# A routed FFN in 39 blocks of 128 rows, three under way at a time, in place of 23 blocks of 256

## The edit

Blocks have 128 rows, and there are 39 of them instead of 23. The units (block, slice) are put in order of 8 x block + 3 x slice, so that three blocks are under way, each a third of the way apart. A unit holds one slice of 512 columns of d_ff (32 up matmuls with 128 columns moving, 8 down matmuls with 512). Down follows one unit behind up instead of two. Three blocks' outputs take six PSUM banks; the two banks left are shared in turns by the up results and the flips. GELU runs as four activations of 128 columns. A slice's next gather waits for the down of the unit that used it, and then has 8 units until the next block uses it.

```diff
-TB = 256
+TB = 128
 NB = 2 * TPC // TB + NEXP - 1
 NSL = DFF // FS
-NU = 2 * NSL
+UNITS = sorted(((b, s) for b in range(NB) for s in range(NSL)), key=lambda u: (8 * u[0] + 3 * u[1], u[0]))
+UNO = {u: n for n, u in enumerate(UNITS)}
+NUN = len(UNITS)
+FLIP_AT = {UNO[(b, 0)] - 3: b for b in range(1, NB)}
...
-    ps_y = psum(stk_D, "ps_y", [128, 2, 1024])
-    ps_h = [psum(stk_D, f"ps_h{i}", [128, 2, TB]) for i in range(3)]
-    ps_x = stk_D.enter_context(nc.psum_tensor("ps_x", [128, 8, 128], BF16))
+    ps_y = psum(stk_D, "ps_y", [128, 3, 1024])
+    ps_h = [psum(stk_D, f"ps_h{i}", [128, 4, TB]) for i in range(2)]
...
+        def turn(i):
+            if i >= 2:
+                what, m = AT_TURN[i - 2]
+                if what == "f":
+                    t.wait_ge(s_xte, m + 1)
+                else:
+                    t.wait_ge(s_gel, m + 1)
...
+        def up(n):
+            b, k = UNITS[n]
+            t.wait_ge(s_wld[k], 16 * (b + 2))
+            if k == 0:
+                t.wait_ge(s_xte, b + 1)
+            turn(TURN_U[n])
+            for c in range(4):
                 for dc in range(8):
-                    mm = t.matmul(ps_h[n % 3][:, c, :], Wsl[:, wsl(s), FS * dc + 128 * j:FS * dc + 128 * (j + 1)],
-                                  xT[:, b % 2, dc, :], start=(dc == 0 and c == 0), stop=(dc == 7 and c == 1))
+                    mm = t.matmul(ps_h[TURN_U[n] % 2][:, c, :], Wsl[:, wsl(k), FS * dc + 128 * c:FS * dc + 128 * (c + 1)],
+                                  xT[:, b % RXT, dc, :], start=(dc == 0 and c == 0), stop=(dc == 7 and c == 3))
             mm.then_inc(s_u, 1)
...
+        def down(n):
+            b, k = UNITS[n]
+            t.wait_ge(s_gel, n + 1)
+            if k == 0 and b >= 3:
+                t.wait_ge(s_ye, b - 2)
+            for dh in range(2):
+                for c in range(4):
+                    mm = t.matmul(ps_y[:, b % 3, 512 * dh:512 * (dh + 1)], hs[:, n % 3, c, :],
+                                  Wsl[:, wsl(k), 8 * FS + D * c + 512 * dh:8 * FS + D * c + 512 * (dh + 1)],
+                                  start=(k == 0 and c == 0), stop=(k == NSL - 1 and c == 3))
+            mm.then_inc(s_dn, 1)
...
+        flip(0)
+        for n in range(NUN):
+            if n in FLIP_AT:
+                flip(FLIP_AT[n])
+            up(n)
+            if n >= 1:
+                down(n - 1)
+        down(NUN - 1)
...
+            if b + 1 < NB:
+                g.wait_ge(s_dn, n + 1)
+                weights(b + 1, k)
```

More of the change, by code:

```diff
@@ L21 @@
 NEXP, DFF = 8, 4096
-TB = 256
+TB = 128
 NB = 2 * TPC // TB + NEXP - 1
 FS = 512
+RXT, RB1 = 4, 5
 NSL = DFF // FS
-NU = 2 * NSL
+UNITS = sorted(((b, s) for b in range(NB) for s in range(NSL)), key=lambda u: (8 * u[0] + 3 * u[1], u[0]))
+UNO = {u: n for n, u in enumerate(UNITS)}
+NUN = len(UNITS)
+FLIP_AT = {UNO[(b, 0)] - 3: b for b in range(1, NB)}
+TURN_F, TURN_U = {0: 0}, {}
+for _n in range(NUN):
+    if _n in FLIP_AT:
+        TURN_F[FLIP_AT[_n]] = len(TURN_F) + len(TURN_U)
+    TURN_U[_n] = len(TURN_F) + len(TURN_U)
+AT_TURN = {t: ("f", b) for b, t in TURN_F.items()}
+AT_TURN.update({t: ("u", n) for n, t in TURN_U.items()})
 FAR = 1.0e6
@@ L126, in build_nc @@
     s_xg = [sem("s_xg0"), sem("s_xg1")]
-    s_b1g = [sem("s_b1g0"), sem("s_b1g1")]
-    s_xtr, s_xte, s_u, s_gel, s_v, s_yb, s_ye = (
-        sem(n) for n in ("s_xtr", "s_xte", "s_u", "s_gel", "s_v", "s_yb", "s_ye"))
+    s_b1g = [sem(f"s_b1g{i}") for i in range(RB1)]
+    s_xtr, s_xte, s_u, s_gel, s_dn, s_ye = (
+        sem(n) for n in ("s_xtr", "s_xte", "s_u", "s_gel", "s_dn", "s_ye"))
     s_yst = [sem("s_yst0"), sem("s_yst1")]
@@ L150, in build_nc @@
     widx = sb(P, "widx", [128, NB, NSL], U32)
-    xidx = sb(P, "xidx", [128, NB, 2], U32)
+    xidx = sb(P, "xidx", [128, NB], U32)
     bidx = sb(P, "bidx", [128, NB], U32)
@@ L159, in build_nc @@
     K_E, K_E8, K_E2048, K_P, K_B = cst[:, 0:8], cst[:, 8:16], cst[:, 16:24], cst[:, 24:25], cst[:, 32:32 + NB]
-    K_SP, K_HP, K_ONE, K_THR = cst[:, 56:64], cst[:, 64:66], cst[:, 72:80], cst[:, 128:192]
+    K_SP, K_ONE, K_THR = cst[:, 80:88], cst[:, 88:96], cst[:, 128:256]
     def stc(c):
@@ L193, in build_nc @@
     Mb = sb(stk_D, "Mb", [128, NCH * NEXP], BF16)
[L194 to L197, removed]
+    xg = sb(stk_D, "xg", [128, 2, D], BF16)
+    b1g = sb(stk_D, "b1g", [128, RB1, DFF // 128], F32)
     stk_R = ExitStack()
@@ L201, in build_nc @@
     tb = sb(stk_R, "tb", [128, 8, 192], F32)
+    rb = sb(stk_R, "rb", [128, 4, 512], F32)
     stk_R.close()
-    yo = sb(stk_D, "yo", [128, 2, 2, D], F32)
+    xT = sb(stk_D, "xT", [128, RXT, 8, TB], BF16)
+    hs = sb(stk_D, "hs", [128, 3, 4, TB], BF16)
+    yo = sb(stk_D, "yo", [128, 2, D], F32)
+    sb(stk_D, "pad", [128, 1952], F32)
     stk_E = ExitStack()
@@ L342, in pe, with flip @@
         mm.then_inc(s_wtr, 1)
[L345 to L349, removed]
+        def turn(i):
[5 more added lines that the diff above has]
+                    t.wait_ge(s_gel, m + 1)
+        def flip(b):
+            t.wait_ge(s_xg[b % 2], 16 * (b // 2 + 1))
+            turn(TURN_F[b])
+            bank = ps_h[TURN_F[b] % 2][:].rearrange("p c t -> p (c t)").bitcast(BF16)
@@ L350, in flip @@
             for dc in range(8):
-                mm = t.transpose(ps_x[:, dc, :], xg[:, b % 2, half, 128 * dc:128 * (dc + 1)], I_b[:])
+                mm = t.transpose(bank[:, 128 * dc:128 * (dc + 1)], xg[:, b % 2, 128 * dc:128 * (dc + 1)], I_b[:])
             mm.then_inc(s_xtr, 1)
[L354 to L357, removed]
+        def up(n):
+            b, k = UNITS[n]
+            t.wait_ge(s_wld[k], 16 * (b + 2))
@@ L367, in up @@
             mm.then_inc(s_u, 1)
[L369 to L384, removed]
@@ L386, in pe @@
-        t.wait_ge(s_wT, 2)
[L387 to L401, removed]
+        def down(n):
[9 more added lines that the diff above has]
+            mm.then_inc(s_dn, 1)
@@ L406, in pe @@
             if i < 2:
-                t.wait_ge(s_ye, 4 * (NB - 1) + 2 * i + 2)
+                t.wait_ge(s_ye, NB)
             else:
@@ L580, in dve @@
         jb, nn = tb[:, 5, 32:32 + NB], tb[:, 6, 32:32 + NB]
[L581 to L586, removed]
+        big = rb[:, 0, 0:128].rearrange("p (e j) -> p e j", j=16)
+        g2 = rb[:, 1, 0:NB * 8].rearrange("p (b e) -> p b e", e=8)
+        ohb = rb[:, 2, 0:NB * 8].rearrange("p (b e) -> p b e", e=8)
+        v.tensor_tensor(out=big, in0=nt.unsqueeze(2).to_broadcast([128, 8, 16]),
+                        in1=K_THR.rearrange("p (e j) -> p e j", j=16), op=ALU.is_gt)
         v.drain()
@@ L621, in dve @@
         v.drain()
[L623 to L630, removed]
+        xr = tb[:, 7, 64:64 + NB]
+        v.scalar_tensor_tensor(out=xr, in0=jb, scalar=K_P, in1=nn, op0=ALU.add, op1=ALU.min)
+        v.drain()
+        v.scalar_tensor_tensor(out=xr, in0=eb, scalar=float(TPC), in1=xr, op0=ALU.mult, op1=ALU.add)
+        v.drain()
+        v.tensor_copy(out=xidx[:], in_=xr)
+        br = tb[:, 5, 128:128 + NB]
         v.tensor_scalar(out=br, in0=eb, scalar1=128.0, scalar2=K_P, op0=ALU.mult, op1=ALU.add)
@@ L633, in dve @@
         v.tensor_copy(out=bidx[:], in_=br)
-        same = tb[:, 6, 64:64 + NB]
+        same = tb[:, 6, 128:128 + NB]
         v.tensor_tensor(out=same[:, 1:NB], in0=eb[:, 1:NB], in1=eb[:, 0:NB - 1], op=ALU.is_equal)
@@ L650, in dve @@
         v.tensor_tensor(out=wgt[:], in0=TMP, in1=EQ, op=ALU.add)
-        off = tb[:, 1, 64:72]
+        off = tb[:, 1, 128:136]
         v.scalar_tensor_tensor(out=off, in0=ba, scalar=float(TB), in1=K_E2048, op0=ALU.mult, op1=ALU.subtract)
@@ L656, in dve @@
             v.drain()
-            v.tensor_reduce(out=tb[:, 2, 64:64 + NCH], in_=TMP, axis=AX.X, op=ALU.add)
+            v.tensor_reduce(out=tb[:, 2, 128:128 + NCH], in_=TMP, axis=AX.X, op=ALU.add)
             v.drain()
-            v.tensor_tensor(out=tb[:, 6 + k, 0:NCH], in0=tb[:, 6 + k, 0:NCH], in1=tb[:, 2, 64:64 + NCH], op=ALU.add)
+            v.tensor_tensor(out=tb[:, 6 + k, 0:NCH], in0=tb[:, 6 + k, 0:NCH], in1=tb[:, 2, 128:128 + NCH], op=ALU.add)
             v.drain()
@@ L664, in dve, with yrows, flipped @@
             v.tensor_copy(out=wT_b[:, 1024 * g:1024 * (g + 1)], in_=ps_y[0:NEXP, g, :]).then_inc(s_wT, 1)
[L667 to L687, removed]
+        def yrows(b):
+            v.wait_ge(s_dn, UNO[(b, NSL - 1)] + 1)
+            if b >= 2:
+                v.wait_ge(s_yst[b % 2], 16 * (b // 2))
+            v.tensor_copy(out=yo[:, b % 2, :], in_=ps_y[:, b % 3, :]).then_inc(s_ye, 1)
+        def flipped(b):
+            v.wait_ge(s_xtr, b + 1)
+            if b >= RXT:
+                v.wait_ge(s_u, UNO[(b - RXT, NSL - 1)] + 1)
+            v.tensor_copy(out=xT[:, b % RXT].rearrange("p c t -> p (c t)"),
+                          in_=ps_h[TURN_F[b] % 2][:].rearrange("p c t -> p (c t)").bitcast(BF16)).then_inc(s_xte, 1)
+        flipped(0)
+        for n in range(NUN):
+            if n in FLIP_AT:
+                flipped(FLIP_AT[n])
```

(65 more changed lines are left out.)

## The computation

```python
x = _layernorm(x + _L0_attn_ref(x, w_qkv))
gate_probs = softmax(einsum('bsd,de->bse', x, Wg) + bg)
topk_probs, topk_idx = top_k(gate_probs, 2)
topk_probs = topk_probs / sum(topk_probs, -1, keepdims=True)
weights = einsum('bske,bsk->bse', onehot(topk_idx), topk_probs)
h = gelu(einsum('bsd,edf->bsef', x, W1) + b1)      # 1024 -> 4096, 8 experts
y = einsum('bsef,efd->bsed', h, W2) + b2           # 4096 -> 1024
x = _layernorm(x + einsum('bsed,bse->bsd', y, weights))
```

## The kernel as it stood

| what | value |
|---|---|
| time, median of 3 runs | 2030.85 us (2027.74 to 2032.97) |
| the profiled execution | 2046.26 us, span of its slowest core 2044.7 us |
| busy PE / DVE / ACT / POOL | 1773.4 / 443.3 / 571.2 / 341.6 us |
| up matmuls (L365), 5,888 of 256 columns | 730.7 us busy, 70.5 us idle before them |
| down matmuls (L378), 2,944 of 512 columns | 712.9 us busy, 0.0 us idle before them |
| GELU (L792), 736 of 256 columns | 308.3 us busy |
| spans of the 8 cores | 1977.4 to 2044.7 us |

### Its profile

The page is one execution under the profiler, slowest core; times in us unless marked ns, Lnnn a source line. Parts: engine busy times, 40 slices in busy tenths (PEclk is TensorE's granted clock), DMA queues, the critical chain, the costliest instruction groups (busy, mean ns, idle before and its releaser), DMA issues.

```text
span 2044.7 us, 36214 instructions; the slowest of 8 cores (1977.4 to 2044.7 us)
## 1 busy us (share of the span) xinstructions
PE 1773.4 (87%) x13922; PEld 1178.5 (58%) x13922; DVE 443.3 (22%) x940; ACT 571.2 (28%) x1484; POOL 341.6 (17%) x359
## 2 busy tenths in 40 slices
PE   4889999980499989997989998999899999999933
PEld 3566666640366656664655665666566666666600
DVE  0366677764000000000000000000000000000057
ACT  1465566540122212221212221222111222222222
POOL 2000000005421111120111220211111112111042
PEclk9999999975699999998999999999788999999955
DMA  9498751069110992398894298169507949500086
GB/s 158 70 224 267 220 174 33 23 112 243 59 32 17 166 180 63 72 166 156 149 181 95 51 192 151 32 124 175 125 1 156 221 98 216 126 22 1 21 277 237
DMA packets 65272, 259.95 MB, mean 127 GB/s; under 512 B 24666, under 2 KB 31434, under 8 KB 52818
## 3 DMA queue, kind: packets, MB, share of 16 engines
q0 software_dynamic: 49488, 183.05, 47.6%
q1 hardware_dynamic: 15618, 74.59, 10.5%
HBM read 865.32 MB, written 74.45 MB: 460 GB/s over the span
## 4 chain that ended last, share of the span: by engine, by line
PE 68%; DMA 14%; DVE 6%; issue 5%; POOL 2%; another core or an unknown queue 2%; ACT 1%; DVEq 1%; ACTq 0%; POOLq 0%; SPq 0%
PE ps_h L365 28%; PE ps_y L378 27%; DMA Wsl<-we,widx 11%; PE ps_qk L251 5%; PE ps_sc L281 2%; DMA wqkv_b<-wqkv 2%; PE ps_pt L323 2%; POOL xs L883 2%; DVE stats L427 1%; DVE probsT L433 1%; DVE t1b L695 1%; PE ps_x L351 1%; PE ps_qk L257 1%; DVEq L710 1%
## 5 line engine op out<-in xcount | busy, mean ns | idle before, releaser
L365 PE MATMUL ps_h<-xT,Wsl 128*128 128x256 bf16 x5888 | 730.7, 279 | 70.5 <-DMA Wsl<-we,widx 56.3
L365 PEld LDWEIGHTS ps_h<-xT,Wsl 128*128 128x128 bf16 x5888 | 586.5, 100 | 222.9 <-issue 86.5
L378 PE MATMUL ps_y<-Wsl,hs 128*128 128x512 bf16 x2944 | 712.9, 386 | 0.0
L792 ACT ACTIVATE hs<-ps_h,b1g 128x256 bf16<-128x256 f32 x736 | 308.3, 470 | 1083.1 <-PE ps_h L365 1059.5
L378 PEld LDWEIGHTS ps_y<-Wsl,hs 128*128 128x128 bf16 x2944 | 292.7, 99 | 281.2 <-issue 38.0
L889 POOL DMA_INDIRECT Wsl<-we,widx x184 | 182.1, 990 | 1099.1 <-PE ps_y L378 1050.3
L672 DVE COPY yo<-ps_y 128x512 f32<-128x512 f32 x92 | 57.1, 684 | 705.9 <-PE ps_y L378 705.9
L427 DVE TENSOR_REDUCE stats<-ps_sc 128x1 f32<-128x384 f32 x256 | 141.2, 556 | 181.6 <-PE ps_sc L285 78.2
L677 DVE COPY xT<-ps_x 128x1024 bf16<-128x1024 bf16 x46 | 31.8, 692 | 656.5 <-PE ps_x L351 642.0
L251 PE MATMUL ps_qk<-xT_S,wqkv_b 128*128 128x128 bf16 x2176 | 136.6, 223 | 30.3 <-DMA mask_b<-maskr 27.7
L760 ACT ACTIVATE probs_u<-ps_sc,stats 128x384 bf16<-128x384 f32 x256 | 147.2, 582 | 28.2 <-DVE stats L427 22.2
(11 more groups left out here) (138 smaller groups left out, 688.6 us busy)
## 6 DMA issues: line engine op xcount, KB each, us to landing
xs<-x1r SPq DMA_DIRECT2D x32, 1024.0 KB, 14.8
ys<-yo SPq DMA_DIRECT2D x23, 1024.0 KB
Wsl<-we POOLq DMA_DIRECT2D x8, 2048.0 KB
xch<-xh SPq DMA_DIRECT2D x16, 512.0 KB, 4.6
out<-outb SPq DMA_DIRECT2D x16, 512.0 KB
wqkv_b<-wqkv POOLq DMA_DIRECT2D x6, 1024.0 KB, 30.6
xT_S<-xt POOLq DMA_DIRECT2D x18, 256.0 KB, 10.5
Wsl<-we,widx POOLq DMA_INDIRECT x184
```

The source lines that it names most:

```text
L365: mm = t.matmul(ps_h[n % 3][:, c, :], Wsl[:, wsl(s), FS * dc + 128 * j:FS * dc + 128 * (j + 1)], xT[:, b % 2, dc, :], start=(dc == 0 and c ...
L378: mm = t.matmul(ps_y[:, tt, 512 * dh:512 * (dh + 1)], hs[:, n % 3, c, 128 * tt:128 * (tt + 1)], Wsl[:, wsl(s), 8 * FS + D * j + 512 * dh:8 ...
L792: s.activation(out=hs[:, n % 3, c, :], in_=ps_h[n % 3][:, c, :], func=AF.Gelu, bias=b1g[:, b % 2, 2 * k + c:2 * k + c + 1]).then_inc(s_gel, 1)
```

## Timing with the edit

Faster: a run takes 8.1% less time than it did.

The kernel with 39 blocks of 128 rows takes 1864.89 us (median of four runs, 1861.74 to 1879.82) against 2031.36 us for the kernel before: a ratio of 0.919, 95% interval 0.9142 to 0.9238, or about 166 us less. The profiled run took 1879.82 us; the span of its slowest core is 1878.1 us, the spans of the eight cores 1799.9 to 1878.1 us.

The account below looks back on a forecast made before the run. TensorE's columns were taken to bound the FFN: 1,298 us falls to 1,113 us, removing 185 us from the end, with weight waits about as before and clock losses staying. Forecast 1,846 us, range 1,815 to 1,890.

Parts of the forecast that it names:

- the rows: TensorE in the FFN: 4,992 rows instead of 5,888 cut 1,298 us to 1,113 us, removing 185 us.
- Short matmuls at the full rate: Up matmuls of a unit: 32 of 128 columns at 56 ns each take 1.78 us, a unit 3.51 us.
- GELU hidden: GELU beside TensorE: four shorter activations stay below 1.7 us and hide under a down and the next up, 3.5 us.
- Weights: Changes of expert slices: about 5 us lost at each of seven, 35 to 40 us; about as much waiting as before.
- The clock at 0.81 through the FFN, the way to a slower kernel: Whole FFN at clock 0.81: 1,374 us plus today's waits, ending near 2,060 us; slower given 0.03.

## Review

### Why the prediction was right, and where it was 19 us short

**The main cause is the rows.** The prediction said that the FFN is bound by TensorE's columns, that 4,992 rows in place of 5,888 remove 185 us, and that this lies on the path that sets the end. The kernel took 1864.89 us in place of 2031.36. With seven blocks of padding put back (46 of 128 rows, 5,888 as before) it took 2082.41 us, 1.0189 of the kernel before: all of the gain was gone, and the arrangement itself cost some 2%. On core 7 these seven blocks lengthened the FFN by 202 us, where 7 x (8 x 3.51 + 0.45) = 200 was expected.

**Short matmuls at the full rate: right.** The price of a 128-column matmul with a weight load of its own was read from the transposes of a flip, 8 in 0.45 us, 56 ns each. The 32 up matmuls of a unit then took 1.79 us, 56 ns each, a unit 3.51 us as forecast, and with no reloads of weights the FFN of core 7, from its first up matmul to its last, took 1113.2 us, where the sum said 1,113 (it holds some 4 us of work that lies outside that stretch). The Trainium skill ("TensorE: Matmul & The Clock Gate", section "Back-to-back issue gap") gives about 81 ns for 128 columns in a sustained stream of weight loads and matmuls; that would have been an estimated 9,984 x 25 ns = 250 us more, and the trace decides against it here. It agrees with the 55.6 ns that the same page states in the section "Wait — 56ns, not 53.3ns?".

**GELU hidden: right.** The four activations take 1.14 us; the next down and up take 3.5 us, and TensorE's waits for GELU come to 2.7 us at most on any core of the profile.

**Weights: the mechanism was right, the wait too small.** The prediction set eight slices of about 12.2 us each against the 93 us that the stagger (three blocks under way, a third apart) leaves them, and concluded "about as much waiting as before". With the blocks one after the other, the time left shrinks to some 44 us; the wait then rose from 60.5 to 291.4 us and the time to 2174.68 us. That is what the stagger is worth at this block size. But even staggered, the waits grew: the mean over the eight cores of the two profiles went from 47 to 60 us, and their number from about 14 to 28 on a core. Removing all reloads gives the price of weights, waits and lost clock together: 2031.36 x (1 - 0.9569) = 88 us in the old kernel and 2031.36 x (0.919 - 0.8735) = 92 us in the new one, each known to some 16 to 20 us, so these times show no growth. On core 7 of the new kernel the price was 1202.6 - 1113.2 = 89 us, of which 66.5 are waits. The rest is in good part the clock: after a wait of 3.21 us a unit's 32 up matmuls took 3.36 us, 105 ns each; the granted clock of 703 to 709 us is 0.50, the lower of the two levels (1.2 in place of 2.4 GHz):

```profile
703.17 3.57 PE L386 MATMUL ps_h<-xT,Wsl 128*128 128x128 bf16 x32 [3.21 <-DMA Wsl<-we,widx]
706.53 3.18 PE L397 MATMUL ps_y<-Wsl,hs 128*128 128x512 bf16 x8
```

**What the prediction did not have: TensorE idle with nothing to wait for.** In the profile of the new kernel four cores, those of one die, stood idle for 10.4 to 39.3 us before up matmuls with nothing to wait for that the profile shows (cores 0 to 3: 10.4, 17.5, 22.5, 39.3 us; cores 4 to 7: 0.3 us at most); in the kernel before no core shows any at this line. The profile's slowest core is the one with 39.3. The same four cores show it, with 3.1 to 28.6 us, in the profiles of the new kernel with 46 blocks, with the blocks in order and without reloads; the other four have 2.4 us at most there.

A late start is not new in itself. Of core 3's 39.3 us, 15.5 lie before the FFN's second unit; in the kernel before, the first up matmul of cores 4 to 7 waited 12.6 to 14.2 us for a copy by VectorE that came late, on core 7:

```profile
PE ps_h L365 <- DVE xT L677: 14.2, 1, 14.2
```

The idle time counts without weights too: with all reloads taken out of both kernels, cores 4 to 7 gained 190 us on average and cores 0 to 3 only 176, where the prediction said 185 and the slowest core sets the time. This idle time and the growth of the waits for weights are of the size of the missing 19 us. How much of the 19 belongs to each was not measured, and why that die alone is hit stays open.

**The clock at 0.81 through the FFN, the way to a slower kernel: did not happen.** In every execution of the new kernel the mean granted clock of a core was 0.913 to 0.940. In the profile, stretches without waits run at 1.00 (at 1500 to 1520 us, for one); the losses follow waits and idle time.

### What to carry to other kernels

When TensorE is full, count the columns it spends on padding first: halving the block cost 1% a unit here (3.51 in place of 3.47 us), down to 128 columns, so rows saved were time saved. But a smaller block also halves the time in which the next weights must come in, and at this block size running the blocks in sequence turned a gain of 8% into a loss of about 7%; spread the release of the weights over several blocks before making blocks small. Price a smaller matmul by a group of the same width in the trace before, and allow for idle time that no wait explains: here it took up to 39 us of a core.

### What the runs showed of the hardware that was not expected

At the start of the FFN, on cores 0 to 3, TensorE ran 24 to 26 matmuls and then single ones. This is the timeline of the new kernel's core 3:

```profile
530.50 2.72 PE L386 MATMUL ps_h<-xT,Wsl 128*128 128x128 bf16 x24 [2.66 <-issue]
534.54 0.27 PE L386 MATMUL ps_h<-xT,Wsl 128*128 128x128 bf16 x1 [1.32 <-issue]
537.07 0.26 PE L386 MATMUL ps_h<-xT,Wsl 128*128 128x128 bf16 x1 [2.26 <-issue]
540.44 0.27 PE L386 MATMUL ps_h<-xT,Wsl 128*128 128x128 bf16 x1 [3.11 <-issue]
...
548.19 3.34 PE L386 MATMUL ps_h<-xT,Wsl 128*128 128x128 bf16 x32 [0.48 <-issue]
```

It took 17.7 us (530.50 to 548.19) for 32 matmuls; core 4 ran its first 64 in 4.85 us. Later on core 3 gaps of 0.45 to 0.63 us come back every 22 to 31 us, at 566, 588, 618, 648 and 676 us. At 588, 618 and 676 us the gap has the same place: three matmuls before the end of an up, with two further units between it and the next flip. A unit now issues 40 matmuls in 3.51 us where the kernel before issued 24 in 3.47 us, and the queue that the profile calls instruction moved 145 packets in place of 117, of some 16 KB each (2.38 MB / 145). From 560 to 680 us that queue moved 11 packets on core 3, so most packets passed without a gap. That the gaps are late refills of TensorE's instructions is a guess from these numbers; it was not tried. The Trainium skill ("Runtime: NRT & Kernel Launch", section "Instruction fetch mechanics") says that instructions are fetched in blocks of 16 KiB and that crossing a block is mostly hidden; no run here isolates it.

A gather whose indices are all out of bounds is not free for GpSimd: with no weights moved, the 312 gathers still kept it busy for 308.7 us, 990 ns each, against 308.5 us with weights. That lies off the path here.
